# Which steps of a feed-forward product carry the next unit's normalisation

### What is the reference?

```python
xn = layernorm(x)
x = x + ssm(xn) + ffn_stack(xn)          # what is computed

# one of the two layers of ffn_stack
h = shift_token(x)
q, k, v = split(h @ wqkv, 3)             # q, k l2-normalised, rotary
x = x + local_attention(q, k, v) @ wo    # 8 heads of 64, windows of 512
h = shift_token(x)
mu, var = h.mean(-1), h.var(-1)
h = (h - mu) / sqrt(var + 1e-5) * lg + lb
a, g = split(h @ w1 + b1, 2)             # 2 x 2730 columns
x = x + (a * gelu(g)) @ w2 + b2
```

### What does the change do?

A table says which blocks of the next unit's normalisation are done in which step of W1. The eight blocks lie in steps 14 to 18 (one, two, two, two, one) in place of one each in steps 14 to 21. ScalarE's and VectorE's programs use the same table; the operations are the same.

```diff
+LNJ = {14: [0], 15: [1, 2], 16: [3, 4], 17: [5, 6], 18: [7]}
...
 def act_program(k, a):
...
-            if f + 1 < NU and 14 <= j < 22:
-                act_ln_apply(k, a, f + 1, j - 14)
+            if f + 1 < NU:
+                for kt in LNJ.get(j, []):
+                    act_ln_apply(k, a, f + 1, kt)
...
 def dve_program(k, v):
...
-            if f + 1 < NU and 14 <= j < 22:
-                dve_ln_t(k, v, f + 1, j - 14)
+            if f + 1 < NU:
+                for kt in LNJ.get(j, []):
+                    dve_ln_t(k, v, f + 1, kt)
```

### What does the profiler show before the change?

One profiled execution on the slowest core, in us unless ns is written; L12 is line 12 of the kernel. 1 busy time (PEld: TensorE's weight loads), 2 busy tenths in 40 slices (PEclk: granted clock), 3 DMA queues, 4 the chain that ended last, 5 costly groups with the idle time before them and its releaser, 6 DMA issues.

```text
span 1665.5 us, 22125 instructions; the slowest of 8 cores (1645.1 to 1665.5 us)
## 1 busy us (share of the span) xinstructions
PE 1456.8 (87%) x7040; PEld 648.4 (39%) x7040; DVE 725.3 (44%) x1350; ACT 623.5 (37%) x878; POOL 262.6 (16%) x211
## 2 busy tenths in 40 slices
PE   1456586769989998999899989998999899999898
PEld 1232232224434443444344434443444344544444
DVE  2352776235534453446344633464346435342222
ACT  3445454333353434452335244423542353220110
POOL 2232444202110111012101210030003002020220
PEclk8777898889999999999999999999999999999999
DMA  9798723595596458845896578554244426666673
GB/s 166 164 199 138 150 58 89 90 190 148 161 158 143 130 146 171 169 135 152 174 176 153 152 171 169 150 144 136 88 127 139 123 81 177 176 224 199 173 236 118
DMA packets 107728, 251.59 MB, mean 151 GB/s; under 512 B 33508, under 2 KB 43108, under 8 KB 103648
## 3 DMA queue, kind: packets, MB, share of 16 engines
q1 hardware_dynamic: 64720, 206.07, 42.6%
q0 software_dynamic: 42896, 44.12, 20.5%
HBM read 281.51 MB, written 56.61 MB: 203 GB/s over the span
## 4 chain that ended last, share of the span: by engine, by line
PE 72%; DMA 9%; DVE 8%; issue 5%; ACT 4%; SPq 0%; DVEq 0%; ACTq 0%; POOL 0%; POOLq 0%
PE psF L726 20%; PE psF L706 15%; PE psF L709 15%; PE psX L606 7%; DMA big<-w_b 4%; PE psX L667 3%; PE psF L606 2%; PE psX L636 2%; DVE big L1105 2%; DMA wq<-wqo_b 2%; PE psX L655 2%; PE psF L655 1%; DVE tmp L1164 1%; DMA ssm<-big 1%; ACT tmp L940 1%
## 5 line engine op out<-in xcount | busy, mean ns | idle before, releaser
L726 PE MATMUL psF<-big 128*128 128x512 bf16 (+1 forms) x1408 | 349.7, 390 | 7.6 <-DMA big<-w_b 7.6
L706 PE MATMUL psF<-stgF,big 128*128 128x512 bf16 (+1 forms) x1408 | 335.7, 382 | 15.9 <-DMA big<-w_b 15.4
L709 PE MATMUL psF<-stgF,big 128*128 128x512 bf16 (+1 forms) x1408 | 333.6, 380 | 0.0
L1246 DVE SCALAR_TENSOR_TENSOR big<-psF,cols,gel 128x512 bf16<-128x512 f32 (+1 forms) x176 | 132.1, 751 | 387.6 <-PE psF L709 301.5
L940 ACT ACTIVATE tmp<-psX,ebias 128x1024 bf16<-128x1024 f32 (+3 forms) x152 | 158.9, 1046 | 153.8 <-PE psX L636 153.5
L966 ACT ACTIVATE gel<-psF,cols 128x512 bf16<-128x512 f32 (+1 forms) x176 | 120.1, 683 | 253.8 <-PE psF L706 253.1
L709 PEld LDWEIGHTS psF<-stgF,big 128*128 128x128 bf16 (+1 forms) x1408 | 138.3, 98 | 167.0 <-issue 2.1
L726 PEld LDWEIGHTS psF<-big 128*128 128x128 bf16 (+1 forms) x1408 | 127.8, 99 | 192.2 <-issue 77.1
L706 PEld LDWEIGHTS psF<-stgF,big 128*128 128x128 bf16 (+1 forms) x1408 | 135.7, 98 | 171.1 <-issue 24.9
L1215 DVE TENSOR_TENSOR tmp<-tmp,mask 128x256 bf16<-128x256 bf16 (+1 forms) x152 | 54.7, 360 | 265.7 <-ACT tmp L940 265.2
L1424 POOL TENSOR_SCALAR ri<-ss 128x8 f32<-128x8 f32 x64 | 16.4, 257 | 830.6 <-DVE ss L1174 789.3
(11 more groups left out here) (121 smaller groups left out, 1336.5 us busy)
## 6 DMA issues: line engine op xcount, KB each, us to landing
big<-w_b SPq DMA_DIRECT2D x336, 256.0 KB
big<-w_b SPq DMA_DIRECT2D x64, 672.0 KB
wq<-wqo_b SPq DMA_DIRECT2D x30, 1024.0 KB, 7.8
w_b<-w1p POOLq DMA_DIRECT2D x8, 2730.0 KB, 71.4
w_b<-w2p POOLq DMA_DIRECT2D x4, 2730.0 KB, 73.4
big<-x SPq DMA_DIRECT2D x16, 512.0 KB, 12.7
wqo_b<-wqo POOLq DMA_DIRECT2D x8, 1024.0 KB, 28.8
wq<-x SPq DMA_DIRECT2D x4, 2048.0 KB, 13.0
```

What stands on the lines that cost most here:

```text
L706: ins = t.matmul(k.psF[0:ln, b + 1, :], w[:, (8 + kt) * ln:(9 + kt) * ln], k.stgF[:, f % 2, kt, :], start=kt == 0, stop=kt == 7)
L709: ins = t.matmul(k.psF[0:ln, b, :], w[:, kt * ln:(kt + 1) * ln], k.stgF[:, f % 2, kt, :], start=kt == 0, stop=kt == 7)
L726: ins = t.matmul(k.psF[:, m % 2, :], k.wring(n)[0:ln, j * 128:(j + 1) * 128], k.hid(j)[0:ln, :], start=j == 0, stop=j == NJ - 1)
L1246: v.scalar_tensor_tensor(k.hid(j)[0:ln, :], k.psF[0:ln, 2 * (j % 2), :], k.cols[0:ln, col:col + 1], k.gel[0:ln, j % 2, :], ALU.add, ALU.mu ...
```

### How fast was the old version?

| | before |
|---|---|
| time, median of 3 runs (lowest to highest) | 1668.5 us (1666.8 to 1852.52) |
| the profiled execution: time, span of its slowest core | 1667.04 us, 1665.5 us |
| span of the 8 cores | 1645.1 to 1665.5 us |
| TensorE busy | 1456.8 us (87%) |
| VectorE, ScalarE busy | 725.3 us (44%), 623.5 us (37%) |
| chain of waits: TensorE, DMA, VectorE, issue, ScalarE | 72%, 9%, 8%, 5%, 4% |
| one GELU (L966), mean | 683 ns |
| one gating (L1246), mean | 751 ns |
| one block of the normalisation: VectorE L1164 + L1166, ScalarE L910 (one taken from the timeline) | 0.68 + 0.69 us, 0.81 us |

### What did the forecast say?

TensorE was taken to set the end, its work being 72% of the chain of waits. Stall 5.8 plus slow matmuls 1.8 gave 7.6 us a unit, 46 us over six, less 3 us: 1625 us, range 1613 to 1643.

### What happened to the run time?

Run time went down by 2.2%.

| | before | changed |
|---|---|---|
| time, median of all runs (3 before, 4 changed) | 1668.5 us | 1632.9 us |
| ratio, 95% interval | | 0.9782, 0.9766 to 0.9798 |
| the profiled execution: time, span of its slowest core | 1667.04, 1665.5 us | 1631.88, 1630.3 us |
| span of the 8 cores | 1645.1 to 1665.5 us | 1615.9 to 1630.3 us |

The change makes the kernel 2.2% faster, about 36 us. Some executions of each kernel here were disturbed (one die slower, at a lower clock); ratios, and the times of the experiments, leave them out. The profile page of the changed kernel has these lines: busy TensorE, the chain of waits by engine, and the W1 and W2 matmuls (L710 and L713 for L706 and L709, L730 for L726).

The account below looks back on a forecast made before the run.

Parts of the forecast that it names:

- TensorE's stall ahead of the second scores: After the last W1 step: TensorE idles 5.83 us, as the first exponential is queued on ScalarE behind the eighth apply and table load.
- doubled steps would be absorbed: Steps 15 to 17 hold two blocks, 2.7 us on VectorE and 1.6 us on ScalarE; W1 waits only for gating two steps back.
- 1.8 us a unit for W2 matmuls: Nine W2 matmuls behind the stall take 3.93 us against 2.12 us ahead of it; the 1.8 us more would go.
- the whole stall of 5.8 us a unit: Between first and second scores, units 0 to 5: exponential possible at about 808.2, so the stall goes; six are 35 us.
- 3 us off for waits for weights: Allowance over the kernel: a few microseconds may return as waits for weights, so 3 us is taken off the gain.
- The strongest way to slower: W1 steps 18 to 21: delayed GELU and gating cost 2 us each in seven units, 56 us, giving about 1679 us.

### Where the prediction was right, and which step of its sum failed

**The main cause.** The kernel became faster because the apply of the eighth block (block 7, counted from 0), the last ScalarE operation of the next unit's normalisation, no longer stands ahead of the attention's first exponential in ScalarE's order. In the kernel before, the second scores of each of six units waited 4.7 to 6.3 us for that exponential, 33.4 us in all; after the change they wait 6.4 us. With block 7 alone put back into step 21 the ratio to the kernel before went from 0.9782 to 0.9941 and the six stalls from 6.4 to 23.4 us: this one block holds 0.0159 x 1668.5 = 26.5 us of the 36 us. With block 6 also back, in step 20, the ratio was 0.9988: 7.8 us more, because that block delays the last GELU (its gating then came 1.45 us after the first scores, in place of 0.25 us). What then remains of the change, two blocks in steps 15 and 16 and none in steps 18 and 19, is worth about 2 us, no difference from the kernel before within its interval (0.9972 to 1.0004).

**What the prediction had right.** It said that TensorE's stall ahead of the second scores is the exponential queued behind the last apply, that it comes in units 0 to 5 alone, and that doubled steps would be absorbed by W1's slack of two steps; the time, 1632.9 us, lies in its range of 1613 to 1643 us. It counted 1.8 us a unit for W2 matmuls that run slowly behind a stall; the W2 groups and the scores behind the stalls measured (8.8 + 1.2) / 6 = 1.7 us. The granted clock of these groups in unit 2 names the reason: 0.51 (the level of 1.2 GHz) behind 5.83 us of idling, 1.00 (2.4 GHz) behind 0.70 us. With block 7 alone put back, 3.53 us of idling still brought 0.59, and the groups stayed slow in all six units (18.7 us in all, against 19.3 us before and 10.5 us with the change). So moving the blocks in part gave back the idle time alone: from 33.4 to 23.4 us of stall the time fell by 0.0059 x 1668.5 = 9.8 us, and from 23.4 to 6.4 us, 17 us less stall, by 26.5 us, as the slow matmuls went too.

**The step that failed.** The mechanism was right, and one term of the sum was too large. The sum took the whole stall of 5.8 us a unit as gone, with the exponential possible "as soon as the first scores end", because ScalarE would load its table right after the last GELU. It didn't: the wait for the first scores came ahead of the load. In unit 2 of the changed kernel the last GELU ended at 792.77 and the load started at 794.18, 0.2 us after those scores ended, with ScalarE idle 1.41 us in between. So 1.28 us of load came behind the scores and 0.7 to 1.1 us of stall was left in each unit, 6.4 us in all. In the kernel before this could not be read from the exponential, whose scores were long there when its load began, but it stood in the row of GELU's table loads (instructions, then busy and mean ns of one, then idle time ahead of them and what ended it):

```profile
L966 ACT ACT_TABLE_LOAD x14 | 18.0, 1283 | 93.9 <-PE psF L706 93.8
```

These 14 loads were preceded by 93.9 us of idle time, 93.8 of it ended by the matmuls that GELU waits for: the load comes behind the wait. When the changed kernel was given a one-column exponential right behind the last GELU, ahead of the wait, the load was early and the six stalls were gone. The kernel then took 0.9734 of the time before, against 0.9781 of the changed kernel beside it; an earlier comparison (0.9794 against 0.9782) showed no gain, so the time is less sure than the stall. The Trainium skill, page "ScalarE: Activation LUTs", section "Step-by-step: what each stage is for", says that a table load is placed right before the instruction that needs it; the traces agree, with the addition that the instruction's wait came ahead of both here.

A second, smaller part is that the stall was taken from unit 2 (5.83 us) for all six; their mean was 33.4 / 6 = 5.56 us, 1.6 us less in all. Together: 46 - 6.4 - 1.6 = 38 us, against 36 us measured; the two parts are the 8 us by which the time lies above the forecast of 1625 us. Unit 6 has no projections beside W1, so its W1 steps are shorter, and two blocks a step made W1 wait 2.1 us there for gatings. The prediction took 3 us off for waits for weights; that the change lengthens those is not shown, but the allowance was of the right size.

**The strongest way to slower** was that doubled steps would make W1 of steps 18 to 21 wait 2 us each in seven units. This was seen in unit 6 alone, and there in two steps, 0.5 and 1.5 us.

### What carries over to other kernels?

Where one engine's order holds the last of a background task ahead of the first instruction of the next stage, end the task some steps earlier: here its position counted, with the amount unchanged, and the last piece counted most (26.5 of 36 us). Price a ScalarE function change as part of the path it stands on, behind the waits of the instruction that needs it, unless an earlier instruction calls the table. If a stall lets TensorE's granted clock fall, shortening it pays twice only when the clock then stays: here it did not with 3.5 to 4 us of stall, and it did with 0.7 to 1.1 us.

### What did the runs show of the hardware?

A switch of ScalarE's table cost 1.28 us in these rows, and at most 0.14 us beside it. With a one-column exponential right behind the last GELU, the GELU ends at 788.32, the load runs from 788.34 to 789.62, and the exponential of one column starts at 789.63. In the kernel before, from the end of the last apply (812.43 + 0.81) to the exponential, it was 1.42 us:

```profile
814.66 1.11 ACT L940 ACTIVATE tmp<-psX,ebias 128x1024 bf16<-128x1024 f32 x1
```
The Trainium skill, page "ScalarE: Activation LUTs", section "What ACT_TABLE_LOAD costs", gives 1283 ns for the load, which agrees, and 1380 ns of drain beside it, which these rows don't show.

A GpSimd multiply made VectorE wait. In the kernel before, in unit 2, the block's first operation in step 20 took 2.26 us in place of 0.68 while GpSimd multiplied the rotary table; it ended 0.55 us after GpSimd did.

```profile
804.92 2.35 POOL L1413 TENSOR_TENSOR tab<-stage,qsk 128x1024 bf16<-128x1024 f32 x1 [28.38 <-DMA stage<-c_tab]
805.56 2.26 DVE L1164 TENSOR_TENSOR tmp<-u,tmp 128x512 f32<-128x512 f32 x1
```

The gating that started just before it (804.89) took its usual 0.75 us. The Trainium skill, page "SBUF — State Buffer", section "SBUF: two separate sides", says that a VectorE operation with two SBUF inputs and a GpSimd operation that reads SBUF exclude each other for a whole instruction; these rows agree. The multiply met this operation in units 0 to 4 (1.34 to 2.28 us); unit 5, which has no such multiply, had the shortest stall of the six (4.70 us).
